# New instruction orders in a two-layer scan and expert kernel, with column sums, gate margins and constants moved to other places on GpSimd

### What is the reference?

```python
# conv part of a layer, on a normalised x
inp, og, fg = split(x @ in_w + in_b, 3)         # inp: silu, og and fg: sigmoid
lam = sigmoid(fg)                                # state (d, e) of a head: (1 - lam_d) * inp_e, decay lam_d
s_h = scan(down the rows) + scan(up the rows)    # h_t = lam_t * h_(t-1) + inp_t
s_w = scan(along the columns) + scan(back)
out = layernorm(sum over d of (s_h + s_w) * og) * gamma + beta
x = x + out @ out_w + out_b
# expert part of layer 0: 16 experts, two of them per token
x = x + sum over e of gate_e * ((silu(t @ w1[e]) * (t @ w2[e])) @ w3[e])      # t = layernorm(x)
# expert part of layer 1: 8 experts of 256 hidden units, two of them per token
x = x + sum over e of gate_e * (gelu(t @ W1[e] + b1[e]) @ W2[e] + b2[e])
```

### What does the change do?

Every engine's list is a new one, and so are the uses of the banks and the places of the identity products (50 in place of 81). `SUM_WAYS` becomes "wh": for chunks 2 to 8 GpSimd also adds the column scans, into `fwd_h`, and the stage `sum_h` of those chunks leaves VectorE's list. Widening the input weights takes two instructions with a broadcast source in place of six, on ScalarE (high parts) and VectorE (low parts); the biases go the same way. GpSimd makes its constants after `a_rstd1` and not before `a_rstd0`, and the centring matrix as well, which VectorE made. The difference of the two best logits (`margin`) moves from VectorE to GpSimd. Layer 1's stores are issued after all gates. Cut to its core:

```diff
-SUM_WAYS = "w"
+SUM_WAYS = "wh"
...
     "PE": (
-        "a_turn0 a_turn1 b_turn0 p_f0 p_f1 p_i0 v_turn0 p_o0 p_i1 p_o1 products0 a_turn2 p_f2 p_i2 p_o2 a_turn3 "
-        "heads0 p_f3 p_i3 p_o3 heads1 e_turn0 e_turn1 heads2 up_a0 a_turn4 up_b0 logits0 up_a1 p_f4 p_i4 p_o4 "
...
+        "a_turn0 b_turn0 p_f0 p_i0 a_turn1 p_o0 v_turn0 p_f1 p_i1 products0 p_o1 heads0 a_turn2 heads1 a_turn3 "
+        "p_f2 p_i2 p_o2 p_f3 e_turn0 e_turn1 up_a0 logits0 p_i3 up_b0 up_a1 up_b1 up_a2 up_b2 up_a3 g_turn0 up_b3 "
...
     "DVE": (
-        "a_stats0 a_stats1 a_parts0 a_parts1 in_w0 a_stats2 b_cols0 a_stats3 v_cols0 add_w0 fwd_w0 out_w0 rev_w0 "
-        "sum_w0 a_stats4 biases0 fwd_h0 rev_h0 add_w1 sum_h0 sum_wh0 fwd_h1 gate_o0 fwd_w1 rev_h1 rev_w1 sum_h1 "
-        "sum_w1 sum_wh1 add_w2 gate_o1 b_res0 fwd_h2 e_stats0 rev_h2 b_res1 sum_h2 fwd_w2 add_w3 rev_w2 e_parts0 "
-        "e_stats1 sum_wh2 in_w1 e_parts1 gate_o2 fwd_w3 fwd_h3 rev_w3 top0 rev_h3 hid0 b_res2 sum_h3 hid1 sum_wh3 "
-        "add_w4 gate_o3 hid2 hid3 fwd_h4 fwd_w4 e_stats2 hid4 hid5 b_res3 hid6 hid7 rev_w4 rev_h4 weigh0 hid8 "
...
+        "a_stats0 a_stats1 a_parts0 in_w0 a_parts1 b_cols0 a_stats2 add_w0 a_stats3 fwd_w0 v_cols0 fwd_h0 rev_w0 "
+        "out_w0 add_w1 sum_w0 rev_h0 fwd_h1 sum_h0 fwd_w1 biases0 sum_wh0 rev_w1 gate_o0 rev_h1 sum_w1 sum_h1 "
+        "sum_wh1 gate_o1 a_stats4 b_res0 e_stats0 b_res1 e_stats1 add_w2 e_parts0 e_parts1 fwd_w2 rev_w2 top0 "
+        "hid0 fwd_h2 hid1 hid2 rev_h2 hid3 add_w3 hid4 hid5 sum_wh2 gate_o2 fwd_h3 hid6 hid7 fwd_w3 weigh0 hid8 "
...
+        "rev_h4 weigh12 hid29 in_w1 hid30 hid31 weigh13 sum_wh4 top2 hid32 gate_o4 weigh14 hid33 add_w5 weigh15 "
...
     "POOL": (
-        "a_rstd0 a_rstd1 a_rstd2 a_rstd3 a_parts2 gate_w0 a_rstd4 b_bias0 b_bias1 b_bias2 a_parts3 b_bias3 split0 "
-        "b_rstd0 b_rstd1 e_rstd0 split1 split2 sum_w2 e_rstd1 split3 a_parts4 b_bias4 b_rstd2 split4 split5 "
...
+        "a_rstd0 a_rstd1 consts0 a_rstd2 a_rstd3 a_parts2 b_bias0 b_bias1 split0 a_parts3 b_rstd0 b_rstd1 e_rstd0 "
+        "gate_w0 e_rstd1 a_rstd4 split1 sum_w2 margin0 gates0 split2 split3 sum_h2 split4 split5 b_bias2 b_rstd2 "
...
 BUSY_BEFORE = (
-    "a_turn0:10 a_turn1:1 products0:9 p_f2:3 a_turn3:4 heads1:3 e_turn0:34 e_turn1:11 up_a1:3 up_b1:1 up_a5:2 ")
+    "a_turn0:10 v_turn0:1 products0:9 heads0:12 heads1:4 p_f3:14 ")
...
             def in_high(l):
                 act.wait_ge(s_in[l], 32)
-                for parity in range(2):
-                    for which in (FORGET, OUTPUT, INPUT):
-                        last = copy(of_parity(in_hi[:, l, which, :], which, parity), in_part(l, which))
-                last.then_inc(s_in_hi, 1)
+                copy(gate_columns(in_hi[:, l, OUTPUT:FORGET + 1, :]), gate_weights_of(l))
+                copy(input_columns(in_hi[:, l, INPUT, :]), input_weights_of(l)).then_inc(s_in_hi, 1)
...
+            def best_margin(u):
+                pool.wait_ge(s_max, u + 1)
+                if u:
+                    pool.wait_ge(s_tm, u)
+                nc.gpsimd.tensor_tensor(margin[:, :], best[:, :, 0], best[:, :, 1], ALU.subtract).then_inc(s_margin, 1)
```

More of the change, by code:

```diff
@@ L259 @@
     (
[4 rows of a table removed]
-    (
-        "a_turn1 p_o1 a_turn3 p_i3 heads3 down1 logits1 up_a15 up_b16 up_b19 down8 down11 logits2 g_turn2 down15 "
-        "x_turn1 g_turn3 up_a41 p_i6 up_b52 up_b54 down26 down29 up_b65 x_turn3 up_b70 a_turn8 up_b74 up_a76 "
-        "up_a78 up_b79 up_b82 down41 g_turn7 up_a93 down47 "),
-    (
[3 rows of a table removed]
-    (
[4 rows of a table removed]
-    (
-        "p_f1 add_h1 add_h2 a_turn4 p_i4 up_a14 down4 up_b18 up_a22 up_b24 up_a27 up_b29 e_turn4 up_a34 p_i5 "
-        "up_a44 up_a46 down20 down22 down25 up_b56 up_a59 a_turn7 up_a63 down31 down32 up_b69 g_turn5 up_b72 p_i8 "
-        "heads8 up_a85 up_a87 up_b89 x_turn6 up_b94 "),
-    (
[4 rows of a table removed]
-    (
[3 rows of a table removed]
-    (
[3 rows of a table removed]
[3 rows of a table added]
+    (
[3 rows of a table added]
+    (
[3 rows of a table added]
+    (
[3 rows of a table added]
+    (
[3 rows of a table added]
+    (
[3 rows of a table added]
+    (
[3 rows of a table added]
+    (
+        "v_turn0 p_o1 heads1 up_a0 up_b1 up_a4 up_a6 up_a8 down1 down3 p_i4 up_a35 up_b36 up_a39 down17 down19 "
+        "p_i6 up_b64 g_turn4 x_turn3 up_a70 logits5 up_a74 up_b75 p_o8 up_a79 down39 up_b85 up_b87 up_b89 up_a92 "
+        "up_b94 "),
 )
@@ L436, in heads_of, with gate_columns, gate_weights_of, input_columns @@
             return both[:, :, 0, :], both[:, :, 1, :]
-        F_B, O_B, I_B, GAMMA, BETA = range(5)
+        O_B, F_B, I_B, GAMMA, BETA = range(5)
         def column(l, which, n=P):
             return columns[0:n, which, l:l + 1]
-        FORGET, INPUT, OUTPUT = range(3)
+        OUTPUT, FORGET, INPUT = range(3)
         GATE_AT, EXPERT_AT, HEADS_AT = LAYERS * D, LAYERS * (D + 16), LAYERS * (D + 16) + 32
-        def in_part(l, which):
-            first = {FORGET: 2, INPUT: 0, OUTPUT: 1}[which] * D
-            return in_raw[:, l, first:first + D] if which != INPUT else in_raw[:, l, first:first + D].rearrange("p (h e) -> p h e", e=2)
-        def of_parity(t, which, parity):
-            return t[:, parity:P:2] if which != INPUT else t.rearrange("p (h d e) -> p h d e", d=2, e=2)[:, :, parity, :]
+        def gate_columns(t):
+            return t.rearrange("p w (d k) -> p w d k", k=2)
+        def gate_weights_of(l):
+            return in_raw[:, l, D:3 * D].rearrange("p (w d) -> p w d", d=D).unsqueeze(3).broadcast_to([P, 2, D, 2])
+        def input_columns(t):
+            return t.rearrange("p (h d e) -> p h d e", d=2, e=2)
+        def input_weights_of(l):
+            return in_raw[:, l, 0:D].rearrange("p (h e) -> p h e", e=2).unsqueeze(2).broadcast_to([P, D // 2, 2, 2])
         def places(c):
@@ L486, in metaformer @@
         s_over = sem("head_sums_placed")
+        s_centred = sem("centring_made")
         s_wide = sem("vectors_widened")
@@ L536, in metaformer @@
         s_margin = sem("margin_ready")
+        s_max = sem("best_found")
         s_best = sem("best_marked")
@@ L708, in _ @@
                     load_up(2)
-                if u >= 2 and layer(u - 2):
-                    store_rows(u - 2)
-            for u in (UNITS - 2, UNITS - 1):
+            for u in range(UNITS - GROUPS, UNITS):
                 store_rows(u)
@@ L733, in _, with constants @@
             last.then_inc(s_pads, 1)
-            link(nc.gpsimd.iota(iota_i[:, :], [[1, 16]], base=0, channel_multiplier=0))
             pool.wait_ge(s_const, 2)
-            by_channel = ident[:, :].rearrange("p (h d e) -> p h d e", d=2, e=2)
-            link(nc.gpsimd.tensor_tensor(over_d[:, :].rearrange("p (h e) -> p h e", e=2), by_channel[:, :, 0, :],
-                                         by_channel[:, :, 1, :], ALU.add))
-            for l in range(LAYERS):
-                nc.gpsimd.tensor_scalar(heads_w[:, l, 0, :], over_d[:, :], -1.0 / D, None, ALU.add).then_inc(s_over, 1)
-            nc.gpsimd.tensor_copy(iota[:, :], iota_i[:, :]).then_inc(s_const, 1)
+            def constants():
+                link(nc.gpsimd.iota(iota_i[:, :], [[1, 16]], base=0, channel_multiplier=0))
+                once = ident[0:D, 0:D].rearrange("p (h e) -> p h e", e=2).unsqueeze(2).broadcast_to([D, D // 2, 2, 2])
+                nc.gpsimd.tensor_scalar(centred_d[:, :].rearrange("p (h d e) -> p h d e", d=2, e=2), once, -1.0 / D, None,
+                                        ALU.add).then_inc(s_centred, 1)
+                by_channel = ident[:, :].rearrange("p (h d e) -> p h d e", d=2, e=2)
+                link(nc.gpsimd.tensor_tensor(over_d[:, :].rearrange("p (h e) -> p h e", e=2), by_channel[:, :, 0, :],
+                                             by_channel[:, :, 1, :], ALU.add))
+                for l in range(LAYERS):
+                    nc.gpsimd.tensor_scalar(heads_w[:, l, 0, :], over_d[:, :], -1.0 / D, None, ALU.add).then_inc(s_over, 1)
+                nc.gpsimd.tensor_copy(iota[:, :], iota_i[:, :]).then_inc(s_const, 1)
             def make_rstd(n, c, eps):
@@ L837, in _ @@
                     add_bias(u)
+                elif kind == "margin":
+                    best_margin(u)
                 elif kind == "gates":
@@ L841, in _ @@
                     adds_pair(nc.gpsimd, pool.wait_ge, u)
+                elif kind == "consts":
+                    constants()
                 elif kind == "gate_w":
@@ L857, in widen_in_biases @@
                 act.wait_ge(s_in_b, 16 * LAYERS)
-                for e in range(2):
-                    copy(wide[:, F_B, e:P:2], vectors[:, 2 * D:3 * D])
-                    copy(wide[:, O_B, e:P:2], vectors[:, D:2 * D])
-                    last = copy(
-                        wide[:, I_B, :].rearrange("p (h d e) -> p h d e", d=2, e=2)[:, :, e, :],
-                        vectors[:, 0:D].rearrange("p (h e) -> p h e", e=2))
-                last.then_inc(s_wide, 1)
```

(38 more changed lines are left out.)

### What does the profiler show before the change?

One profiled execution on the slowest core, in us unless ns is written; L12 is line 12 of the kernel. 1 busy time (PEld: TensorE's weight loads), 2 busy tenths in 40 slices (PEclk: granted clock), 3 DMA queues, 4 the chain that ended last, 5 costly groups with the idle time before them and its releaser, 6 DMA issues.

```text
span 236.4 us, 3790 instructions
## 1 busy us (share of the span) xinstructions
PE 218.6 (92%) x1078; PEld 139.6 (59%) x1078; DVE 182.1 (77%) x532; ACT 171.8 (73%) x407; POOL 139.6 (59%) x222
## 2 busy tenths in 40 slices
PE   6998997679989989999999999999999999999991
PEld 6886996554756446675555456744645547374540
DVE  3769999999997688889999979952795695435133
ACT  5689988986556567649985366799989987695460
POOL 7486556954449869974623786676183466616121
PEclk9979999999999999999999999999999999999999
DMA  3079900007970880097195000052006000070630
GB/s 104 12 185 194 176 2 3 0 6 175 209 152 6 182 174 0 10 209 146 27 223 114 0 3 0 5 135 42 0 3 177 4 1 0 3 193 11 142 82 22
DMA packets 19088, 18.51 MB, mean 78 GB/s; under 512 B 5606, under 2 KB 12924, under 8 KB 19068
## 3 DMA queue, kind: packets, MB, share of 16 engines
q1 hardware_dynamic: 19068, 18.28, 35.9%
HBM read 17.56 MB, written 0.72 MB: 77 GB/s over the span
## 4 chain that ended last, share of the span: by engine, by line
PE 36%; DVE 28%; ACT 15%; issue 10%; POOL 9%; POOLq 0%; DVEq 0%; ACTq 0%
PE SPARE L1567 13%; PE SPARE L1427 9%; PE SPARE L1428 8%; DVE hidden L1338 5%; PE SPARE L1443 3%; ACT silu_h L1027 2%; ACT norm_e L901 2%; POOL rstd_e L754 2%; DVE SPARE L1248 2%; DVE gated L1281 2%; DVE fwd_w L1217 2%; DVE lam_rw L1227 2%; PE SPARE L1498 2%; POOL rstd_a L754 1%; DVE stats_e L1164 1%
## 5 line engine op out<-in xcount | busy, mean ns | idle before, releaser
L1427 PE MATMUL SPARE<-tok_z,up_hi 128*128 128x512 f32 x192 | 81.5, 424 | 2.6 <-DVE hidden L1338 2.1
L1428 PE MATMUL SPARE<-tok_z,up_lo 128*128 128x512 f32 x192 | 75.6, 394 | 0.0
L626 POOL TENSOR_TENSOR total<-total,weighted 128x512 f32<-128x512 f32 x39 | 50.2, 1286 | 32.0 <-DVE weighted L1362 19.6
L1567 PE MATMUL SPARE<-hidden,down 128*64 128x512 f32 x256 | 60.9, 603 | 1.1 <-DVE hidden L1338 0.8
L1027 ACT ACTIVATE silu_h<-SPARE 128x512 f32<-128x512 f32 x64 | 37.7, 599 | 22.0 <-PE SPARE L1428 19.7
L1427 PEld LDWEIGHTS SPARE<-tok_z,up_hi 128*128 128x128 f32 x192 | 36.1, 188 | 27.5 <-issue 13.0
L1338 DVE TENSOR_TENSOR hidden<-silu_h,SPARE 128x512 f32<-128x512 f32 x64 | 42.1, 678 | 9.5 <-ACT silu_h L1027 8.0
L1428 PEld LDWEIGHTS SPARE<-tok_z,up_lo 128*128 128x128 f32 x192 | 36.2, 189 | 5.8
L1567 PEld LDWEIGHTS SPARE<-hidden,down 128*64 128x64 f32 x256 | 16.1, 136 | 31.6 <-issue 25.4
L1034 ACT ACTIVATE hidden<-SPARE,expert_bias 128x512 f32<-128x512 f32 x32 | 21.9, 685 | 6.3 <-PE SPARE L1567 5.8
L1440 PE MATMUL SPARE<-ident 128*128 128x128 f32 x162 | 23.2, 302 | 3.0 <-POOL ident L726 1.9
(11 more groups left out here) (132 smaller groups left out, 360.9 us busy)
## 6 DMA issues: line engine op xcount, KB each, us to landing
gates_b<-gates_dram SPq DMA_DIRECT2D x12, 512.0 KB, 8.3
gates_b<-gates_dram SPq DMA_DIRECT2D x18, 256.0 KB, 4.3
up_raw<-in_L_ffn_w_dram SPq DMA_DIRECT2D x4, 384.0 KB, 7.6
gates_b<-gates_dram SPq DMA_DIRECT2D x2, 768.0 KB, 12.0
up_raw<-in_L_ffn_W_dram SPq DMA_DIRECT2D x2, 512.0 KB, 15.5
up_raw<-in_L_ffn_w_dram SPq DMA_DIRECT2D x4, 128.0 KB, 2.8
down<-in_L_ffn_w_dram SPq DMA_DIRECT2D x1, 512.0 KB, 10.8
down<-in_L_ffn_W_dram SPq DMA_DIRECT2D x1, 512.0 KB, 4.3
```

Source lines behind the costliest of these rows:

```text
L626: nc_engine.tensor_tensor(t, t, weighted[:, q % WEIGHED_RING, :], ALU.add).then_inc(s_sum, 1)
L1427: nc.tensor.matmul(dst, hi, z, start=True, stop=False)
L1428: return nc.tensor.matmul(dst, lo, z, start=False, stop=True)
L1567: last = nc.tensor.matmul(spare("down", q)[k * D:(k + 1) * D, :], w, hidden[:, at, :], start=(j == 0), stop=(j == chunks - 1))
```

### How fast was the old version?

| what | value |
|---|---|
| time, median of 3 | 237.87 us (237.5 to 238.17) |
| profiled execution's own time | 238.65 us |
| its span | 236.4 us |
| mean granted TensorE clock | 0.993 |
| TensorE (PE) busy | 218.6 us, 92% |
| VectorE (DVE) busy | 182.1 us, 77% |
| ScalarE (ACT) busy | 171.8 us, 73% |
| GpSimd (POOL) busy | 139.6 us, 59% |
| chain that ended last | PE 36%, DVE 28%, ACT 15%, issue 10%, POOL 9% |

### Faster or slower?

Faster: a run takes 5.9% less time than it did.

| | before | after |
|---|---|---|
| time, median | 238.02 us (237.5 to 238.42) | 223.94 us (223.18 to 224.28) |
| ratio, 95% interval | 1 | 0.9405 (0.9375 to 0.9436) |
| span of the profiled execution | 236.4 us | 222.5 us |
| PE busy | 218.6 us, 92% | 210.1 us, 94% |
| DVE busy | 182.1 us, 77% | 180.3 us, 81% |

The change takes 14.1 us off. The forecast was 232.4 us, with a range that ended at 228.5 us.

The account below looks back on a forecast made before the run. TensorE bounds from 60 us on, VectorE's list earlier. 237.9 us, less 8 for an earlier first expert product, plus 2.5 for stalls and dropped fillers, gives 232.4 us, range 228.5 to 237.2.

Parts of the forecast that it names:

- What bounds where: TensorE bounds from 60 us on, VectorE earlier (9.78 and 9.79 us of 10 busy between 20 and 40 us).
- 8 us earlier: Front: first expert product comes 8 us earlier, at about 31 us, from about 10 us leaving VectorE's list.
- The stages that it named: Ahead of hid0 VectorE loses six scans, a row input, column sum, two all-scan sums, one gating, second layer's input weights.
- the chain through ScalarE and GpSimd: Ahead of the first unit's normalisation: this chain is also needed, so about 10 us counts as 8.
- 2.5 us added for stalls and dropped fillers: Layer 0: returning scans bring some stalls back, and fillers fall to 50 from 81; 2.5 us taken off the gain.
- 9 us of slack on VectorE: Layer 0, before's 60 to 140 us: VectorE has about 9 us idle for the scans that return among the products.
- Seven column sums of 683 ns leave VectorE: Layer 0: seven column sums of 683 ns leave VectorE, making room for the returning scans.
- The way to the other side: GpSimd's row and column sums, 1285 ns each, before every gating, VectorE behind TensorE, early clock fall: 240 us; slower 0.12.

Follow-up runs that it names:

- the parts in the lists of before: Kernel before with its lists, banks and identity products, but column sums and margins on GpSimd, two-instruction weights and later constants: 247.15 us (1.037).

### Why the prediction had the way right and the size wrong

The main cause: the new lists let VectorE begin layer 0's 64 expert products 15.3 us earlier (first one at 30.09 us, 45.40 before), and, with column sums, margins and set-up in their new places, it loses only 1.2 us on the way to the last. The time fell by 14.1 us. (In another execution of the kernel after, of 225.31 us, the first product came at 31.46 us, 13.9 us earlier.) The step of the forecast that failed is the size of this earlier start: it counted 8 us.

- **What bounds where: right.** The forecast said that VectorE's list bounds the front, that TensorE fills its time with identity products there, and that an earlier stream is the gain. With the new lists, banks and identity products alone (margins, weights and constants as before, column sums on VectorE, but in SBUF) VectorE's first product came at 31.03 us and the kernel took 231.47 us, 6.6 us under the kernel before.

- **8 us earlier: too small.** The sum counted about 10 us of work that leaves VectorE's list ahead of the first product and cut it to 8 for the chain through ScalarE and GpSimd. The stages that it named come to 11.5 us by its own prices (six scans of 1.2, five stages of 0.68, and 0.9 for the weights); one sum of all scans among them stays ahead, which leaves 10.9 us in the trace of before. And the chain cost nothing. Measured were 12.0 us on TensorE (39.02 to 27.07 us) and 15.3 us on VectorE. VectorE's busy time ahead of its first product fell from 38.15 to 24.68 us, by 13.5, and its idle time, where a longer chain would show, fell too, from 7.25 to 5.41. Beyond the moved stages, two casts that took 1.23 and 1.34 us took 0.23 each (2.1 us), and a margin of 0.71 us went. The casts' excess could have been read in the trace of before: 128x128 elements that took five times as long as the same cast at 5.5 us, both times while GpSimd worked at 1.3 us operations. With GpSimd's row sum moved away, in the kernel before, the first cast took 0.23 us.

- **Which start counts: the wrong mark.** The forecast measured the stream from TensorE's first expert product. In the kernel before, that one ran 6.4 us ahead of VectorE's first (45.40 us), which frees the banks; TensorE waited 1.8 us for it and made more identity products. The stream's pace begins with VectorE's first product. An addition of 6.7 us on VectorE ahead of it cost 9.0 us, one of 6.8 us in the middle of layer 0 cost 9.2: neither was made up, so a later start counts in full. An earlier one does only if the stretch behind it doesn't grow: with the lists alone 14.4 us at the start became 6.6 us of time.

- **2.5 us added for stalls and dropped fillers (identity products): 1.4 us in its place.** From VectorE's first to its last product layer 0 grew by 1.2 us, and the rest by 0.2. The step behind it, that the moved scans meet 9 us of slack on VectorE, holds with the parts in place: its idle time in layer 0 fell from 12.2 to 3.7 us. With the lists alone layer 0 took 120.4 us and not 115.0. Putting the column sums back on VectorE, in SBUF, cost 4.6 us, the margins 1.4, set-up weights and constants 2.0 (the last two not clear of their uncertainty). As to the fillers, 50 were enough in the profiled execution: the granted clock was 1.00 in each of its three stretches, while with none the kernel took 4.0 us more.

- **Seven column sums of 683 ns leave VectorE: true, and no saving.** The sum behind them rose from 686 ns, with the column scans read turned from PSUM, to 1345 ns. Two things make that. Read turned, with a stride of 16 elements from SBUF it takes 1049 ns in the median even where GpSimd no longer adds the column sums, while a sum of the same size read straight on takes 684 ns. And beside GpSimd's operations it is longer still: three of the seven, each begun while a GpSimd addition or weight split ran, took 1.44 to 2.13 us. What the move brought is not less work than before, but that, within the new lists, VectorE has 3.4 us less than with the sums there in SBUF (180.3 us busy for 183.7). Whether it brings anything over sums in PSUM, as before, no run shows: VectorE's time per chunk, 1369 and 1345 ns, would be about the same. The scan back also leaves its PSUM bank; no run shows what that is worth. The Trainium skill (SBUF — State Buffer, section "SBUF: two separate sides") says that a VectorE operation with two SBUF inputs shares a lock with GpSimd operations that read SBUF, and the loser blocks; the trace agrees: a subtraction of 128x128 with both inputs in SBUF, 0.29 us elsewhere, took 1.33 us behind a GpSimd split. The Trainium skill (SBUF — State Buffer, section "Door 1") says that each access which crosses to a new line of 16 bytes pays a penalty; the trace agrees: with steps of 64 bytes the sum takes 1049 ns for 684.

- **The way to the other side: real, but elsewhere.** The forecast feared row and column sum one after the other on GpSimd, 240 us. With the parts in the lists of before, at places that I chose, that kind of harm came: 247.15 us, with ScalarE waiting 6.1 us for a margin behind GpSimd's sums. In the new lists layer 0 grew by 1.2 us only.

What stays open: how much of the lists' 6.6 us belongs to which engine's list (no run mixes them), what the new lists take with the column sums in PSUM, and whether better places for the parts exist in the old lists.

### What carries over to other kernels?

Where two engines are both nearly full behind a start, find the first instruction that both depend on, and sum the earlier engine's work and idle time ahead of it: moving that instruction moves the end as long as the stretch behind it doesn't grow (15.3 us gave 13.9 here, 14.4 us with the lists alone gave 6.6), and a delay on the full engine went through whole in both places where it was tried. Judge a move of work between engines by what its reader then costs, as the sum that read PSUM before and a strided SBUF tile after: one took 0.69 us, the other 1.35. And test a part in lists written for it: the same parts, put into the old lists at places not tuned, cost 9 us; in the new lists the kernel is 7.5 us faster with them than with the sums on VectorE in SBUF and the other parts as before.

### What did the runs show of the hardware?

- A VectorE cast of 128x128 took 1.23 to 1.34 us where it started just behind a GpSimd operation of 1.3 us, and 0.23 us alone or where it started 0.19 us ahead of one. It goes the other way too: in the kernel after GpSimd's margin of 128x4, 0.20 us at 87.38 us, took 1.01 us at 164.15 us, where it started 0.12 us behind VectorE's sum of two SBUF tiles (1.07 us). So what started first kept the other waiting.
- GpSimd's addition of 128x512 took 1289 ns straight on and 2051 ns when it read both inputs with a step of 64 bytes.
- TensorE's granted clock falls early in some executions and not in others of the same lists, and even of the same kernel: two executions of the kernel after had 0.50 and 1.00 from 16 to 18 us. With the column sums back on VectorE, the row of the stretches says:

```profile
16.00:18.00 2.00, 2.00 (x12) 2.00 (x11) 1.97 (x6) 1.97 (x6) 1.36 (x2) 0.50 1.12 212
```

At 0.50, the lower of its two levels (1.2 GHz), 24 identity products took 4.47 us there; at 1.00 in the kernel after, the higher one (2.4 GHz), they took 2.84 us. Both had been idle for under 0.4 us at a time between 6 and 10 us. VectorE's first product then came 1.2 to 1.4 us later (31.29 us here, 31.46 in the other execution of the kernel after, for 30.09), so differences of 1 to 2 us between these kernels are partly this; what sets it was not settled.
